# Padded rows of the W2 tile, and a product with the low part that is two columns narrower

## The diff under test

Both W2 tiles had rows of 258 float32r elements. `w2_hi` now has rows of 272 elements, of which 258 are used; `w2_lo` has rows of 256. The product of the high part of the hidden features with `w2_lo` covers 256 columns and leaves the last two columns of the PSUM region as they are. The order of the three products stays. A memset of the two columns of `w2_lo` is gone.

```diff
+    W2ROW = D + 16
...
-        w2_hi, w2_lo = sb("w2_hi", [P, HC, W2N], F32R), sb("w2_lo", [P, HC, W2N], F32R)
+        w2_hi, w2_lo = sb("w2_hi", [P, HC, W2ROW], F32R), sb("w2_lo", [P, HC, D], F32R)
...
+            def w2_chunk(bank, k, hc):
+                nodes = slice(k * N, (k + 1) * N)
+                o = ps[:, bank, 0:W2N]
+                nc.tensor.matmul(o, h_lo[:, hc, nodes], w2_hi[:, hc, 0:W2N], start=hc == 0, stop=False)
+                nc.tensor.matmul(o[:, 0:D], h_hi[:, hc, nodes], w2_lo[:, hc, :], start=False, stop=False)
+                return nc.tensor.matmul(o, h_hi[:, hc, nodes], w2_hi[:, hc, 0:W2N], start=False, stop=hc == HC - 1)
...
             def w2_product(g, k):
...
-                    mm = split_product(ps[:, W2_BANK[k], 0:W2N],
-                                       (h_hi[:, hc, k * N:(k + 1) * N], h_lo[:, hc, k * N:(k + 1) * N]),
-                                       (w2_hi[:, hc, :], w2_lo[:, hc, :]), hc == 0, hc == HC - 1)
+                    mm = w2_chunk(W2_BANK[k], k, hc)
...
             def w2_last(g):
...
-                        mm = split_product(ps[:, LAST_BANK[k], 0:W2N],
-                                           (h_hi[:, hc, k * N:(k + 1) * N], h_lo[:, hc, k * N:(k + 1) * N]),
-                                           (w2_hi[:, hc, :], w2_lo[:, hc, :]), hc == 0, hc == HC - 1)
+                        mm = w2_chunk(LAST_BANK[k], k, hc)
...
-                Q.memset(w2_lo[:, :, D:W2N].bitcast(F32), 0.0)
...
-            Q.tensor_tensor(w2_lo[:, :, 0:D], w2_c[:], w2_hi[:, :, 0:D].bitcast(F32),
+            Q.tensor_tensor(w2_lo[:], w2_c[:], w2_hi[:, :, 0:D].bitcast(F32),
```

## What the kernel has to compute

```python
x = _layernorm(x + _L0_gnn_ref(x, adj, nodemask, Wqk, Wv))       # softmax(...) * (x @ Wv)
x = _layernorm(x + _L1_gnn_ref(x, adj, W1, b1, gamma, beta, W2, b2))

# inside _L1_gnn_ref
h = relu(hypergraph_conv(x, adj, W1, b1))     # 256 -> 512 features
h = layer_norm(h, gamma, beta)
y = hypergraph_conv(h, adj, W2, b2)           # 512 -> 256 features
return y + x
```

## The kernel as it stood

| | |
|---|---|
| time, median of 3 runs | 421.1 us (421.1 to 421.5) |
| the profiled execution: its time, its span | 420.35 us, 418.5 us |
| granted TensorE clock, mean | 0.992 |
| TensorE matmul busy | 398.6 us (95% of the span), 2644 instructions |
| VectorE busy | 328.5 us (79%) |
| ScalarE busy | 258.2 us (62%) |
| GpSimd busy | 209.4 us (50%) |

### One profiled run, no edit

How to read it: one execution, slowest core, us unless ns; L and a number is a source line. 1 busy time by engine, 2 the same in 40 slices (tenths; PEclk the granted TensorE clock), 3 DMA queues, 4 the chain that set the end, 5 groups by cost and what they waited for, 6 DMA issues and landing times. The chain is left out here.

```text
span 418.5 us, 7781 instructions
## 1 busy us (share of the span) xinstructions
PE 398.6 (95%) x2644; PEld 360.0 (86%) x2644; DVE 328.5 (79%) x1083; ACT 258.2 (62%) x456; POOL 209.4 (50%) x174
## 2 busy tenths in 40 slices
PE   7979999999999999999999999999999999999871
PEld 6858989989898989989898998989898888989661
DVE  2555969788887979888787978888797988879565
ACT  3447546685847657675765668585765848575662
POOL 0563536465363636555464636646463743746332
PEclk9989999999999999999999999999999999999998
DMA  8710505223161513326161323416161231510102
GB/s 264 286 71 0 202 2 152 81 74 149 51 202 50 177 79 79 123 60 194 52 199 52 99 110 70 180 50 202 51 176 78 64 139 50 152 51 27 50 2 100
DMA packets 19487, 44.48 MB, mean 106 GB/s; under 512 B 4340, under 2 KB 4468, under 8 KB 19444
## 3 DMA queue, kind: packets, MB, share of 16 engines
q1 hardware_dynamic: 19160, 43.20, 31.3%
q10 hardware_dynamic: 288, 0.79, 0.5%
HBM read 35.56 MB, written 8.42 MB: 105 GB/s over the span
## 5 line engine op out<-in xcount | busy, mean ns | idle before, releaser
L262 PE MATMUL ps<-w_hi,h_lo 128*128 128x258 f32 x256 | 73.9, 289 | 0.0
L262 PE MATMUL ps<-w_hi,h_hi 128*128 128x258 f32 x256 | 73.0, 285 | 0.0
L262 PE MATMUL ps<-w_lo,h_hi 128*128 128x258 f32 x256 | 72.3, 282 | 0.0
L672 DVE TENSOR_TENSOR h_lo<-h,h_hi 128x512 fp32r<-128x512 f32 x64 | 57.7, 902 | 15.7 <-ACT h_hi L481 15.7
L872 POOL TENSOR_TENSOR base<-x,b_half 128x1024 f32<-128x1024 f32 x16 | 38.7, 2416 | 54.1 <-DVE f L715 54.1
L478 ACT ACTIVATE h<-ps,vec_cols 128x512 f32<-128x512 f32 x64 | 43.5, 680 | 32.3 <-PE ps L262 31.3
L877 POOL TENSOR_TENSOR q<-sq 128x512 f32<-128x512 f32 x31 | 44.4, 1431 | 30.0 <-ACT sq L485 30.0
L262 PE MATMUL ps<-zt_hi,w_lo 128*128 128x512 f32 x128 | 55.8, 436 | 0.0
L262 PE MATMUL ps<-zt_hi,w_hi 128*128 128x512 f32 x128 | 50.9, 398 | 0.0
L262 PE MATMUL ps<-zt_lo,w_hi 128*128 128x512 f32 x128 | 50.6, 395 | 0.0
L262 PEld LDWEIGHTS ps<-w_lo,h_hi 128*128 128x128 f32 x256 | 48.8, 191 | 0.0
(11 more groups left out here) (104 smaller groups left out, 1012.2 us busy)
## 6 DMA issues: line engine op xcount, KB each, us to landing
xt_in<-in_xt SPq DMA_DIRECT2D x16, 512.0 KB, 7.8
x_in<-in_x SPq DMA_DIRECT2D x16, 512.0 KB, 7.4
out_x<-y SPq DMA_DIRECT2D x15, 512.0 KB, 2.6
at_in<-in_adj_t SPq DMA_DIRECT2D x16, 256.0 KB, 5.6
a_in<-in_adj SPq DMA_DIRECT2D x16, 256.0 KB, 5.9
mask_in<-in_nodemask SPq DMA_DIRECT2D x16, 256.0 KB, 6.4
dn_rows<-dn_dram SPq DMA_DIRECT2D x16, 256.0 KB, 4.7
f<-in_w_t SPq DMA_DIRECT2D x2, 512.0 KB, 9.2
```

The lines of the kernel that those rows point to most:

```text
L262: mm = nc.tensor.matmul(o, w[a], m[b], start=first and j == 0, stop=last and j == 2)
L672: V.tensor_tensor(h_lo[:, hc, :], h[:, hc, :], h_hi[:, hc, :].bitcast(F32), ALU.subtract).then_inc(s["h_lo_ready"], 1)
```

## Timing with the edit

The edit cost 1.2% of the run time.

The changed kernel is slower: 426.8 us (424.3 to 428.4, 6 runs) against 421.3 us (420.8 to 423.2, 6 runs) of the kernel before beside it, a ratio of 1.0117 with a 95% interval of 1.0077 to 1.0157. The profiled execution took 426.92 us, with a span of 425.0 us.

The account below looks back on a forecast made before the run. The prediction took TensorE to bound the kernel, busy in all 25.00 us of a steady stretch. From 421.1 us it took 240 x 7.2 ns = 1.7 us for the low product, nothing for padding: 419.4 us, range 416.4 to 420.9.

Parts of the forecast that it names:

- TensorE sets the time, and its gain comes off the span, unless a hidden wait appears: Steady stretch, 200 to 225 us: TensorE busy in all 25.00 us, so its gain shortens the span unless a wait is hidden.
- A memset fewer on GpSimd isn't worth counting: GpSimd at the kernel's start: the removed memset was given no share of the forecast time.
- The low product saves 7.2 ns for each of its 256 matmuls, 1.7 us in all: Low W2 product: 256 instead of 258 columns saves 7.2 ns a matmul, counted for 240 of 256, 1.7 us.
- The padding gives nothing, since rows at different offsets ran alike: W2 rows: padding gains nothing, as each chunk's three matmuls took 0.36 to 0.37 us; the rival repair gave 3.2 us more.
- The strongest way to the other side: changing width costs 7 ns a change, 422.9 us: W2 products: two width changes in each of 256 chunks cost 3.6 us, less 1.8 gained; chance of slower 0.06.

## Looking back

### Why the prediction was wrong

The main cause of the slower time is not in the matmuls: it is a delay of 0.3 us on GpSimd in one step, the eleventh of fifteen, which the removed memset brought, and two encounters that it set off, in each of which GpSimd started just ahead of VectorE and held VectorE's operation up. In the profiled execution that step took 28.04 us instead of 24.01, 4.0 of the 6.6 us by which the span grew; one more step in which TensorE waited for VectorE (0.9), a later start (0.8) and TensorE's pace (0.8) are the rest. Moving only that memset off GpSimd in the kernel before made it 0.33% slower (0.09% to 0.58%), 1.4 us, with the same late operation in the same step. How the 5.5 us between the medians (421.3 and 426.8 us) divide over other executions isn't shown, since the changed kernel was profiled once.

**TensorE sets the time, and its gain comes off the span, unless a hidden wait appears.** True, and the exception decided. In the plain step looked at after the change, VectorE's `xt_lo` (the low part of the transposed input that the next product reads) was ready 0.2 us before TensorE wanted it. A TensorE that is busy in all 25.00 us of a window says nothing of how near the next wait is. The trace of before already had one step of 25.10 us, with a wait of 0.8 us for xt_lo; the prediction rests on the timeline of a single step, and the others were not compared.

**A memset fewer on GpSimd isn't worth counting.** This step failed most. In the four traces of kernels without the memset on GpSimd, GpSimd's sum `base` (features and half the bias) starts 0.43 to 0.45 us after VectorE's `f`, the operation that it waits for, ends in the eleventh step; in the six with it, 0.13 to 0.17 us everywhere. The late sum holds VectorE's `h_lo` (the low part of the hidden features, one operation for each of four chunks) longer, GpSimd's sum of squares `q` then starts just ahead of the second `h_lo`, and that takes 1.77 us instead of 0.68. The memset's own time doesn't matter; the place of what follows it does. With GpSimd's masked adjacency made to wait until `xt_lo` is written, the late sum alone makes the step 25.41 us instead of 24.08. Without that wait the masks have already landed by then, the adjacency starts 0.06 us ahead of VectorE's `nmr` (a layer-norm product of 4 columns, 0.16 us alone and 1.22 us here), and TensorE idles for 2.12 us; after that its granted clock was 0.50 from 297.6 to 301.0 us.

The Trainium skill, page "SBUF — State Buffer", section "Who interferes with whom", says that VectorE and GpSimd share one pair of ports, that a VectorE operation with two inputs in SBUF contends with a GpSimd operation that reads SBUF, and that the order of issue decides which of the two is blocked. The traces agree in both directions: h_lo 0.68 and q 1.60 us with h_lo first, 1.77 and 1.30 with q first.

**The low product saves 7.2 ns for each of its 256 matmuls, 1.7 us in all.** Mis-sized: the W2 matmuls start 120.6 ns apart with the narrow product against 121.1 without, at the old addresses, so the saving is some 0.5 ns a matmul on the mean of three, 1.5 ns for each narrow one, 0.4 us in all. The prediction took the gap between 113.9 ns (value product, 256 columns) and 121.1 ns (W2, 258 columns) for one of width; the two also differ in where their operands lie. With all later tiles 192 bytes further, the same two products run at 119.5 and 120.0 to 120.3 ns, less than 1 ns apart.

**The padding gives nothing, since rows at different offsets ran alike.** The comparison looked only at offsets within one tile. What the layout does is move everything behind it by 192 bytes, and that was not considered. An unused tile of 192 bytes alone took the value product from 113.6 to 119.5 ns a matmul and the plain step from 24.01 to 24.08 us: 5.9 ns x 384 = 2.3 us, of which the W2 product gives 0.6 to 0.8 back (120.0 to 120.3 ns for 768 matmuls instead of 121.1) and the W1 product some 0.4 (233 ns for 384 matmuls instead of 234). The net by the lengths of the steps, 1.0 us, is more than the 0.4 us won by the narrow product. Which of the moved tiles matters, and by what rule, wasn't tried.

**The strongest way to the other side: changing width costs 7 ns a change, 422.9 us.** The side was right, the mechanism not: with the two widths in turn at the old addresses TensorE's plain step was no longer (23.98 to 24.00 us).

What the runs leave open: the first W1 matmul of the changed kernel came 0.8 us later than before in the profiled executions, and 1.05 us later with the adjacency made to wait in both. That doesn't seem to belong to the change. In the three traces in which the warm-up of 28 matmuls took 6.0 to 6.2 us that matmul came at 34.8 to 34.9 us, in the seven in which it took 4.7 to 5.4 us at 33.2 to 34.1 us, and the whole change with the memset back and the wait is one of the seven (33.54 us). What sets the warm-up's length wasn't isolated. Open, too, is the change's own share in the number of stalled steps apart from the eleventh: one in the trace of before and two after. With the memset back the change was still 0.55% slower (0.19% to 0.91%) than the kernel before, with nine stalled steps in its trace, and the pace explains 0.2% of that.

### What to carry to other kernels

Where operations of two engines hold each other up and start within a few tenths of a microsecond of each other, order them by a wait: holding the masked adjacency back until xt_lo was written, with nothing else changed, took the kernel before from 426.3 to 418.9 us (ratio 0.983, 0.977 to 0.988), more than either part of the change was thought to win. Before pricing nanoseconds on the busiest engine, list the length of every step and the slack of the operand that it waits for last; one longer step in fifteen can be a race that any edit tips. A layout change moves every tile behind it, and removing an instruction moves every later one of its engine: test a change with both held still. Time the unchanged kernel beside each change: its level moved by 6 us between sets of runs, more than the effect looked for.

### What the runs showed of the hardware

- One instruction fewer at GpSimd's start delays one operation some 275 us later by 0.3 us, at the same place in four traces (0.43 to 0.45 us from release to start instead of 0.13 to 0.17). In these four an instruction packet of 8 KB starts 0.63 to 0.69 us after that operation's start; in the six traces without the delay it starts 4.9 to 6.2 us ahead of it, while GpSimd waits. The Trainium skill, page "Runtime: NRT & Kernel Launch", section "Instruction fetch mechanics", says that engines fetch instructions in blocks and that crossing from one to the next is mostly hidden; the packets speak for such a crossing that isn't hidden, but don't prove it, as they don't name their engine.
- Matmuls of one shape, with the same operations around them, start 113.6 to 114.1 ns apart at one set of tile addresses and 119.1 to 119.6 ns at a set 192 bytes further, at a granted clock of 1.00.
- The kernel before took 421.3, 426.3 and 427.7 us in three sets of runs, and 418.8 to 419.8 us once the masked adjacency had to wait for `xt_lo`. In the traces the adjacency starts ahead of `nmr` or `xt_lo` only in steps in which it doesn't wait for the masks' transfer, so the landing time decides; the kernel before itself has no trace of the two slower sets.
- After 2.12 us of idle TensorE the granted clock was 0.50, the level of 1.2 GHz, from 297.6 to 301.0 us in the changed kernel, and a window of 3 us at 0.50 followed an equal wait in the kernel with the narrow product alone; after 2.08 us in the kernel before with its memset on VectorE it stayed at 1.00.
- Eight matmuls of 256 float32 columns took 2.02 us at 1.00 and 3.67 us with the granted clock at 0.50, each time behind 1.9 us of idle TensorE.
